# State space layer: the copy of a row of B moves behind a state's last decay, and scans and reading products are reordered

### Which function is being tuned?

```python
def _L2_attn_ref(x, W_in, conv_w, conv_b, W_x, W_dt, b_dt, A_log, D, W_out):
    ...
    xp = xi @ W_x
    delta = jax.nn.softplus(xp[..., :1] @ W_dt.T + b_dt)
    Bp = xp[..., 1:d_state + 1]
    Cp = xp[..., d_state + 1:]
    A = -jnp.exp(A_log)
    def step(h, inp):
        x_t, dt, Bt, Ct = inp
        A_bar = jnp.exp(dt[..., None] * A)
        h = A_bar * h + dt[..., None] * Bt[:, None, :] * x_t[..., None]
        y_t = jnp.einsum('bds,bs->bd', h, Ct) + D * x_t
        return (h, y_t)
    ...
    y = jnp.swapaxes(ys, 0, 1)
    y = y * jax.nn.silu(z)
    return y @ W_out
```

### What does the change do?

On ScalarE the copy of the row of B for state s+2 is issued after the decay of chunk 3 of state s; before, it was issued after the decay of chunk 1. On VectorE the order is rewritten so that two scans of a state stand between the previous state's last reading product and this state's first, and the previous state's last two reading products stand next to each other. Operations, buffers and counts stay the same.

```diff
-                        if m == 1 and s + AHEAD < NS:
+                        if m == CH - 1 and s + AHEAD < NS:
                             n = s + AHEAD
                             act.wait_ge(input_spread, s + 1)
...
+                    def read(i):
                         dve.wait_ge(reader_spread, i // CH + 1)
                         dve.wait_ge(states_ready, i + 1)
                         if i >= 3:
                             dve.wait_ge(summed, i - 2)
                         nc.vector.tensor_tensor(hc[:, i % 3, :], psC[:], h[:, i % 3, :], ALU.mult).then_inc(read_ready, 1)
...
                     scan(0)
-                    for i in range(N):
-                        if i + 1 < N:
-                            scan(i + 1)
...
+                    for s in range(NS):
+                        i = s * CH
+                        scan(i + 1)
+                        scan(i + 2)
+                        read(i)
+                        scan(i + 3)
+                        read(i + 1)
+                        if s + 1 < NS:
+                            scan(i + CH)
+                        read(i + 2)
+                        read(i + 3)
```

More of the change, by code:

```diff
@@ L2424, in scan @@
                         nc.vector.tensor_tensor_scan(h[:, i % 3, :], decay[:, i % 2, :], u[:, i % 3, :], 0.0, ALU.mult, ALU.add).then_inc(states_ready, 1)
-                    nc.vector.memset(decay[:], 0.0).then_inc(starts_cleared, 1)
-                    dve.wait_ge(starts_cleared, 1)
-                    scan(0)
-                    for i in range(N):
-                        if i + 1 < N:
-                            scan(i + 1)
+                    def read(i):
                         dve.wait_ge(reader_spread, i // CH + 1)
@@ L2436, in _ @@
                         nc.vector.tensor_tensor(hc[:, i % 3, :], psC[:], h[:, i % 3, :], ALU.mult).then_inc(read_ready, 1)
+                    nc.vector.memset(decay[:], 0.0).then_inc(starts_cleared, 1)
+                    dve.wait_ge(starts_cleared, 1)
+                    scan(0)
+                    for s in range(NS):
[9 more added lines that the diff above has]
+                        read(i + 3)
                     for m in range(CH):
```

### What does the profiler show before the change?

One profiled execution on the slowest core, in us unless ns is written; L12 is line 12 of the kernel. 1 busy time (PEld: TensorE's weight loads), 2 busy tenths in 40 slices (PEclk: granted clock), 3 DMA queues, 4 the chain that ended last, 5 costly groups with the idle time before them and its releaser, 6 DMA issues. The chain is left out here.

```text
span 2785.2 us, 38678 instructions
## 1 busy us (share of the span) xinstructions
PE 2356.0 (85%) x15024; PEld 1366.0 (49%) x15024; DVE 1455.3 (52%) x2285; ACT 1055.5 (38%) x1896; POOL 382.4 (14%) x659
## 2 busy tenths in 40 slices
PE   3999999868999598999996675976879799698778
PEld 1344444435699363444543442441227657364447
DVE  4777777323221366888881873335666433223333
ACT  2566666412111234777773561224222233021310
POOL 2453000000000300000001520003430000000100
PEclk8899999987999797999998677987688899898779
DMA  6976544020353898555430001001004430200200
GB/s 189 246 185 160 103 92 62 1 95 1 150 220 129 249 288 221 96 117 104 88 46 33 12 1 58 28 1 62 0 0 154 166 149 1 93 3 0 99 0 8
DMA packets 108213, 258.59 MB, mean 93 GB/s; under 512 B 11808, under 2 KB 83072, under 8 KB 94080
## 3 DMA queue, kind: packets, MB, share of 16 engines
q1 hardware_dynamic: 101696, 203.71, 27.7%
q0 software_dynamic: 2736, 39.37, 4.2%
q10 hardware_dynamic: 3600, 13.04, 1.2%
HBM read 211.26 MB, written 44.83 MB: 92 GB/s over the span
## 5 line engine op out<-in xcount | busy, mean ns | idle before, releaser
L666 DVE TENSOR_REDUCE sta_parts<-sta_psA 128x1 f32<-128x1024 f32 x544 | 625.7, 1187 | 186.9 <-PE sta_psA L583 185.2
L724 ACT ACTIVATE sta_probs<-sta_psS 128x512 f32<-128x512 f32 x1056 | 575.8, 596 | 274.2 <-PE sta_psS L594 272.1
L594 PE MATMUL sta_psS<-L_xattn_qS,L_xattn_kst 99*128 99x256 bf16 x2112 | 355.8, 278 | 11.5 <-ACT sta_probs L724 6.6
L583 PE MATMUL sta_psA<-L_xattn_kst,L_xattn_qS 99*128 99x512 bf16 x1088 | 293.2, 387 | 45.9 <-PEq L59 31.0
L594 PEld LDWEIGHTS sta_psS<-L_xattn_qS,L_xattn_kst 99*128 99x128 bf16 x2112 | 161.2, 98 | 259.3 <-ACT sta_probs L724 183.6
L603 PE MATMUL sta_psO<-sta_probs,L_xattna_V 128*32 128x256 f32 x2560 | 189.5, 385 | 0.0
L583 PEld LDWEIGHTS sta_psA<-L_xattn_kst,L_xattn_qS 99*128 99x128 bf16 x1088 | 104.2, 99 | 130.5 <-DVE sta_parts L666 43.8
L202 ACT ACT_TABLE_LOAD x14 | 18.0, 1283 | 331.6 <-PEq L59 331.6
L2385 PE MATMUL l2t_psY<-l2t_hc,top_consts_weights 128*128 128x512 f32 x128 | 96.4, 863 | 26.7 <-DVE l2t_hc L2436 26.6
L603 PE MATMUL sta_psO<-sta_probs,L_xattn_V 128*32 128x256 f32 x1536 | 114.5, 389 | 0.0
L1008 ACT ACTIVATE sht_probs<-sht_psS 128x768 f32<-128x768 f32 (+1 forms) x64 | 55.3, 864 | 148.6 <-PE sht_psS L852 99.8
(11 more groups left out here) (625 smaller groups left out, 3967.2 us busy)
## 6 DMA issues: line engine op xcount, KB each, us to landing
L_xattn_kst<-L_xattn_keys SPq DMA_DIRECT2D x186, 136.0 KB, 4.9
L_xattn_kst<-L_xattn_keys SPq DMA_DIRECT2D x186, 128.0 KB, 4.5
L_xattn_values<-prj_rows SPq DMA_DIRECT2D x64, 256.0 KB, 3.8
L_xattn_keys<-prj_parts SPq DMA_DIRECT2D x32, 384.0 KB, 4.0
L_xattna_V<-in_ctxV SPq DMA_DIRECT2D x5, 2048.0 KB, 11.8
L_xattna_V<-L_xattn_values SPq DMA_DIRECT2D x5, 2048.0 KB, 11.0
l2f_W<-in_M SPq DMA_DIRECT2D x10, 1024.0 KB, 7.6
L_xattn_keys<-sta_bparts SPq DMA_DIRECT2D x24, 384.0 KB, 7.3
```

Of the source, the lines that this page charges most:

```text
L583: last = nc.tensor.matmul(psA[:, u % 2, col:col + rhs.shape[1]], lhsT, rhs, start=True, stop=True)
L594: last = nc.tensor.matmul(psS[:, at % 2, j * T:(j + 1) * T], lhsT, rhs, start=True, stop=True)
L666: nc.vector.tensor_reduce(into(parts[:, u // n % 2]), view(psA[:, u % 2, :]), AX.X, ALU.max).then_inc(max_taken, 1)
L724: nc.scalar.activation(probs[:, u % NP, i * 512:(i + 1) * 512], psS[:, at % 2, :], ACT.Exp, scale=scale).then_inc(probs_ready, 1)
```

### What were the times without the change?

| | |
|---|---|
| time, median of 3 | 2783.0 us |
| profiled execution, its own time | 2787.06 us |
| profiled execution, span | 2785.2 us |
| VectorE busy, whole span | 1455.3 us (52%) |
| TensorE matmul busy, whole span | 2356.0 us (85%) |
| ScalarE busy, whole span | 1055.5 us (38%) |
| 64 scans (L2424), busy, mean | 77.6 us, 1214 ns |
| 64 GpSimd inputs u (L2415), busy, mean | 80.9 us, 1267 ns |

### Faster or slower?

New time over old: 0.988, so faster.

The kernel with the change took 2751.1 us (median of four executions, 2743.6 to 2752.0) against 2782.8 us before: a ratio of 0.988 (95% interval 0.986 to 0.990). Timed twice more, on two chips and each time beside fresh executions of the kernel before, it took 2749.6 against 2787.9 us (0.986, 0.983 to 0.988) and 2748.0 against 2788.2 us (0.985, 0.983 to 0.987). The time forecast was 2739 us, in a range of 2731 to 2752.

The account below looks back on a forecast made before the run. VectorE was taken to bound the stretch, by its own work and one stall a state. Of 51.0 us of waits some 6 stay; gaining about 45 us, less a little at the start, gives 2739 us, range 2731 to 2752.

Parts of the forecast that it names:

- one stall a state: In the scan stretch: besides its own work, VectorE waits for a decay behind the copied row of B, in 14 states.
- this chain closes again in the new order: From chunk 2's reading product through TensorE and the copy to the next such product: 7.3 to 7.5 us a state.
- the floor of either order: VectorE's own work in the scans, without waits: 109.9 us over 63 steps, 1.74 us a step, 6.98 us a state.
- the 43.4 us of waits: VectorE's time before scans for a decay, between 1910.0 and 2070.9 us, subtracted to get its own work.
- the row of C needs two scans to hide in: On VectorE, the change gives the row of C about 2.4 us of scans to hide in, so 7.6 us go.
- The 7.6 us of waits for it: VectorE's waits before reading products for the row of C, claimed to go with the change.
- The forecast gain of 45 us: Of 51.0 us of waits in the scan stretch, some 6 us stay, so about 45 us are gained.
- about 1 us for the start: The gain was taken as a little less at the start, where TensorE is still slow.
- The rival: TensorE's clock stays lower: six products a state 11.3 us, 181 us in all, 2803 us; slower by over 0.3%: chance 0.03.

### Why was the prediction right in its direction and short of its size?

**What made the kernel faster.** The main cause is the new place of the copy on ScalarE. Before, the copy stood ahead of a decay that VectorE wanted at once, and ScalarE stood still in it until TensorE had spread the row of B; VectorE waited 42.5 us for decays behind a copy, in 13 states. Moved behind the state's last decay, the copy holds up the next state's first decay instead, which VectorE wants two scans later. With this one line changed and nothing else, the recurrence (from its first scan to the first product with z behind it) fell from 163.2 to 116.9 us and the kernel took 2746.4 and, in a second set, 2744.0 us, against 2787.5 and 2788.2 us before.

**What the forecast had right.** It held that the recurrence is VectorE's own work and one stall a state, that the chain last product, row of C, last sum, row of B, copy, decay, scan makes the stall, and that this chain closes again in the new order at 7.3 to 7.5 us a state. The trace shows 7.39 us in the undisturbed states, and the links as forecast: 3.17 us for sum, row of C and sum, 2.37 us from the start of the row of B to the scan. When TensorE spread the row of B ahead of a state's third sum, out of this chain, states fell to 7.30 us, and with a fourth buffer for h as well to 6.84.

**The step that failed: "the floor of either order".** The forecast took VectorE's own pace from the old order, 6.98 us a state, as valid for the new one. (The sum itself gives 7.03: the 43.4 us of waits that it took off include 0.87 us ahead of the very first scan, outside the 160.9 us.) The new order's own pace is 7.30. It puts a scan right behind the product whose buffer it overwrites, twice a state. Such a scan starts 0.79 us after the product's start in place of 0.58, and once the row of B was out of the chain a state was 7.30 us with three buffers for h and 6.84 with four. That this cost little was luck: the chain of 7.39 us lay over it, and with a fourth buffer as the only addition the kernel took 2750.9 us, no less than without it. The Trainium skill, in "VectorE: DVE Perf Modes", section "The DRAIN you can't avoid", states that a semaphore after each operation cost nothing in a row of copies. For these instructions the trace differs: waiting on the product just ahead costs 0.21 us, and the measurement decides.

**The second step that failed: that the row of C needs two scans to hide in.** The 7.6 us of waits for it were counted as a gain of the new order. In part they were a result of the other stall. In the kernel before TensorE idled 2 us in a typical state, its granted clock then fell from 1.00 to about 0.50, and its sums, 1.89 us each, came late, so that the row of C started late (windows of that kernel; TensorE's busy time first, granted clock third from the end):

```profile
1955.90:1957.80 1.90, 0.00 (x0) 0.00 (x0) 1.80 (x3) 1.22 (x3) 0.44 (x1) 1.00 0.00 0
...
1959.50:1961.50 2.00, 2.00 (x3) 0.50 (x2) 2.00 (x4) 0.15 (x1) 1.56 (x2) 0.51 0.00 0
```

With the copy moved and the old order kept, waits for the row of C are 3.4 us in 3 states, not 7.6 us in 11, and in the others one scan hides it but for 0.16 us. So some 5 us were left for the new order to win, and it gave back more: 7.39 us against 7.04 in an undisturbed state, and a recurrence of 121.0 to 124.4 us against 116.9. By itself it made the kernel slower, 2810.7 against 2787.5 us, because its pair of scans runs straight into the copy.

**Where the missing microseconds are.** The forecast gain of 45 us means a recurrence of 118.2 us, and that is 16 states of 7.39 us. It was 124.4, 121.0 and 122.5 us in three executions. In the first of these, waits above the usual 0.23 us in the second to fourth state, where TensorE starts at 1.2 GHz and the second state has four more sums, are 2.6 us. Two later falls of the clock are 3.7 us more. In the second there was no such fall, only 2.9 us at the start. The forecast left about 1 us for the start, 2739 us where 45 us less would be 2738, and it took the lower clock as all or nothing. What makes the clock fall in a steady state is open. With a matmul put into TensorE's gap there was no later fall, but one of the three executions without it had none either. The first median, 2751.1 us, lies 0.9 us inside the slow end of the range, 2752 us, and the two others, 2749.6 and 2748.0 us, not far from it: the range held without a term for these falls.

**The rest of the time.** The code outside the recurrence is the same in all kernels but for four added matmuls in three of them, and yet it took 2616 to 2631 us (span less recurrence) in the fourteen profiled executions. That spread is larger than what is left between forecast and result, so the 12 us between 2739 and the first median cannot be shared out exactly. The rival, that the clock stays low throughout, did not come about: the granted clock was 1.00 in most of the recurrence.

### What carries over to other kernels?

When an engine that takes its work in a fixed order carries a copy that has to wait, put it ahead of an operation whose result is not wanted yet, not of the one that is wanted at once; here that one line alone shortened the recurrence more than the whole change did (116.9 against 121.0 to 124.4 us). Before an order is rewritten to hide a wait, ask how much of that wait is a consequence of the stall that is being removed, and run the smaller edit alone. When operations are reordered over a ring of buffers, look up which operation each reuse now waits for: one buffer less than the new order wants puts a wait between neighbours on one engine.

### What did the runs show of the hardware that was not expected?

A scan that waits for a count given by the VectorE instruction just ahead, a product, starts 0.79 us after that product's start; one that waits for an older count starts after 0.58 us, before the product's 0.66 us are over.

TensorE can be busy without a gap and stay at 1.2 GHz. Six matmuls were added to its idle time ahead of the first sum, in the kernel that spreads the row of B earlier and has four buffers for h. With these on 33 rows, and 33-row and 128-row matmuls alternating behind them, it was busy 18.0 of 18 us from 1913 to 1931 us at a granted clock of 0.50. Without added matmuls the kernel that only spreads the row of B earlier shows the like: 33-row and 128-row matmuls in turn, nearly 16 us busy without a gap from its first sum on, at 0.50. With the added ones on 128 rows the clock rose within 5 us of their start, fell in the pause behind them, and was up for good 7 us after the first scan in place of 21; the recurrence was 112.3 us long in place of 118.9. The Trainium skill, in "TensorE: Matmul & The Clock Gate", Part 1, says that the gate follows how busy TensorE has been recently. By busy time alone these two runs do not come out of that. The added matmuls differed in rows, weights and data, and each kernel was profiled once, so which difference counts is open.
